# Two transformer layers on eight cores: another written order for the last block, from its down-projection to its store

## The chip, the cores and the metric

The kernel runs on all 8 cores of one Trainium2 chip. Each core computes one of the eight sequences of the input; the cores exchange nothing. The metric is the device time of the slowest core, in microseconds (us).

## What is computed

Cut from the reference; `x` has the shape (8, 4096, 1024), one slice of 4096 x 1024 for each core:

```python
x = x + sigmoid_attention(layernorm(x))            # layer 0: causal, 16 heads, K, Q, V are signed copies
n = layernorm(x)
x = x + (silu(n @ wg.T) * (n @ wu.T)) @ wd.T       # 1024 -> 3072 -> 1024, weights are int / 127
n = layernorm(x)
q, k, v = split(n @ W_qkv + b_qkv)                 # layer 1: one head, span of 256 keys
s = (q @ k.T) / 512 * band_mask                    # no softmax
x = x + layernorm_w_b(s @ v)
x_dq = clip(round(x * 127 / absmax_row), -128, 127) * absmax_row / 127
x = x + x_dq @ ternary.T * scale + bias            # 1024 -> 1024, weights -1, 0, 1
```

## The kernel before

A core works on 8 blocks of 512 tokens (4 tiles of 128). `Plan` makes one list of items, each a kind with a block and a number, and the five engine programs walk that same list: each issues its own part of an item and leaves out items that it has no part in. So the list fixes the order on every engine, and semaphores do the rest. Up to the last block the list is merged from streams by costs. Behind the gate and up products of the last block (`LAST`, 7), nothing else is left to merge with, and the list is what `last_items` writes out.

The kinds of the last block's end, with the lines of the profile of before:

- `y.n` (n 0 to 23): the down-projection, 8 matmuls of 128x512 (L929) with one weight load of 512 KB. `y.0` to `y.11` make the first pair of token tiles, `y.12` to `y.23` the second. VectorE adds the sums to `x` (L1289) behind `y.5`, `y.11`, `y.17`, `y.23`.
- `a2.i`, `b2.i`, `t2.i`: the norm of tile i: statistics (L1110 to L1115 on VectorE, the power -0.5 on GpSimd, L721), the normalised copy `xnt` (L1121), its transposes (L888) and their copy to `kl` (L1310). In `b2` GpSimd also adds the norm's bias to `x` (L742).
- `q.n`: a query feature of one pair of tiles (q.0 to q.7 the first, q.8 to q.15 the second), 8 matmuls of 128x256 (L974), evacuated by ScalarE to `h` (L826). `r.g`: the row of bias products of pair g (L985), evacuated by ScalarE to `srow` (L834).
- `v.i` and `v.(4+i)`: the two halves of the values of tile i, 8 matmuls and two loads each (L913), evacuated by VectorE to `vl` (L1345).
- `s.j`: band scores (L994, and L996 with `srow`), masked by VectorE (L1352). `o.(2i)`, `o.(2i+1)`: sums over the band for tile i (L1003), copied out by ScalarE (L844).
- `ap.i`, `bp.i`: the norm behind the attention and the addition to `x` (L1271, L1275). `a3.i`, `b3.i`, `c3.i`: the next norm (centred by ScalarE, L801; the rows' maximum on VectorE from L1138; the bias on GpSimd, L746) and the rounding to `xq` (L1156, L1161). I call `ap` to `c3` of a tile its chain.
- `t3.i`: transposes of `xq` (L888), copied by ScalarE to `fm` (L829). `z.i`, `z.(4+i)`: the ternary product of tile i, 8 matmuls and two loads each (L913), added to `x` by VectorE (L1358). `st.i`: the store of tile i (SyncE).

Weights come through a ring of five places of 512 KB (`WRING`); a load is issued by SyncE once the last matmul that reads its place is done, and SyncE issues in the order of the list, stores too. There are seven PSUM banks for the products here (F and S in the profile are three and four of them), each taken again once its last reader has freed it (`wait_free`). Scores wait for the row and the queries to be copied out, sums for the values of their tile, since the items `o` read `vl` and `fq`.

## Time and profile before

| | us |
|---|---|
| timed runs | 2448.73, 2453.15, 2641.69 |
| median of these | 2453.15 |
| the profiled execution's own time | 2446.07 |
| its span, first to last instruction of the slowest core (core 7) | 2444.2 |
| the last `y` run begins | 2302.1 |
| the eight spans | 2427.2 to 2444.2 |

Times in a profile count from the start of the span, on core 7. The execution's time is 1.9 us above the span. The one run of 2641.69 is of a disturbed execution and stays out of the comparison. TensorE (PE) is busy for 92% of the span; the part that the change touches is the last 142 us.

### The profile page before, as it was taken

What the parts mean: (1) busy time and instruction counts of PE and PEld (TensorE: products, weight loads), DVE (VectorE), ACT (ScalarE), POOL (GpSimd) and SP (SyncE); (2) the same over time, 40 slices, a digit from 0 to 9 for tenths busy, and PEclk for the clock granted to TensorE, in tenths of its full rate; (3) what the DMA queues carried; (4) which work ended last, traced back from release to release, by engine and by line L of the source; (5) the groups of instructions that cost most, each with busy time, mean ns of one, the idle gap of its engine ahead of it and who ended that gap; (6) DMA issues with size and microseconds to landing.
All of it is one profiled execution on the core that took longest, in us unless ns stands there. A gap on an engine that the chain in (4) does not pass through costs nothing.

```text
span 2444.2 us, 44828 instructions; the slowest of 8 cores (2427.2 to 2444.2 us)
## 1 busy us (share of the span) xinstructions
PE 2238.1 (92%) x13202; PEld 936.5 (38%) x13202; DVE 1225.1 (50%) x2307; ACT 1239.1 (51%) x1517; POOL 313.0 (13%) x327
## 2 busy tenths in 40 slices
PE   4888989998999899998999999999999999999976
PEld 1433334334443333333333344333333333344443
DVE  5543557534683547535475253652434631338455
ACT  3223235333554356555666656767668777642012
POOL 3110122102110201102010020110110100201022
PEclk9899989999999999999999999999999999899998
DMA  9998877785568843476235663346733355514664
GB/s 182 193 175 167 262 180 156 177 278 181 130 168 225 262 134 113 153 242 203 96 123 164 230 207 104 122 133 205 246 123 113 113 171 186 164 63 133 221 232 164
DMA packets 143633, 421.32 MB, mean 172 GB/s; under 512 B 15600, under 2 KB 27888, under 8 KB 143088
## 3 DMA queue, kind: packets, MB, share of 16 engines
q1 hardware_dynamic: 130272, 364.98, 46.4%
q0 software_dynamic: 13136, 53.48, 13.5%
q8 instruction: 124, 2.03, 0.4%
q14 instruction: 101, 0.83, 0.1%
HBM read 410.01 MB, written 58.72 MB: 192 GB/s over the span
## 4 chain that ended last, share of the span: by engine, by line
PE 74%; DVE 9%; DMA 8%; issue 6%; ACT 2%; POOL 1%; SPq 0%; DVEq 0%; ACTq 0%; POOLq 0%
PE F L903 20%; PE F L929 11%; PE S L864 10%; PE O L880 9%; PE F L913 8%; PE F L974 5%; DMA w<-wgu 3%; DMA w<-wb 2%; PE F L888 2%; PE S L903 2%; DMA wb<-w 2%; ACT at L785 2%; PE F L994 2%; PE F L893 1%; DVE st L1110 1%
## 5 line engine op out<-in xcount | busy, mean ns | idle before, releaser
L785 ACT ACTIVATE at<-S 128x1024 bf16<-128x1024 f32 (+3 forms) x1152 | 1034.1, 951 | 777.0 <-PE S L864 775.5
L903 PE MATMUL F<-fq,w 128*128 128x512 bf16 x2784 | 666.0, 384 | 25.3 <-DMA w<-wgu 20.2
L903 PEld LDWEIGHTS F<-fq,w 128*128 128x128 bf16 x2784 | 253.9, 98 | 389.6 <-issue 127.9
L929 PE MATMUL F<-w,h 128*128 128x512 bf16 x1440 | 343.3, 381 | 12.4 <-DMA w<-wb 9.4
L864 PE MATMUL S<-qh,kv 64*128 64x512 bf16 (+1 forms) x2240 | 332.9, 369 | 18.6 <-ACT at L785 11.1
L721 POOL TENSOR_TENSOR rs<-ve,half 128x1 f32<-128x1 f32 x160 | 105.3, 659 | 1640.3 <-DVE ve L1115 1632.5
L880 PE MATMUL O<-at,kv 128*64 128x512 bf16 (+1 forms) x2240 | 284.7, 374 | 10.1 <-DVE at L1245 8.2
L1335 DVE SCALAR_TENSOR_TENSOR sg<-F,sg 128x512 f32<-128x512 f32 x175 | 120.9, 691 | 277.1 <-ACT sg L816 272.5
L929 PEld LDWEIGHTS F<-w,h 128*128 128x128 bf16 x1440 | 129.5, 98 | 197.7 <-issue 65.4
L816 ACT ACTIVATE sg<-F 128x512 f32<-128x512 f32 x175 | 105.1, 600 | 158.7 <-PE F L903 151.2
L880 PEld LDWEIGHTS O<-at,kv 128*64 128x64 bf16 x2240 | 105.5, 110 | 180.2 <-issue 124.2
L864 PEld LDWEIGHTS S<-qh,kv 64*128 64x128 bf16 x2240 | 77.7, 94 | 249.0 <-issue 240.9
L1341 DVE TENSOR_TENSOR h<-sg,F 128x512 bf16<-128x512 f32 x173 | 118.6, 685 | 94.3 <-PE F L903 91.1
L1245 DVE TENSOR_TENSOR at<-at,tri 128x256 bf16<-128x256 bf16 x256 | 71.1, 290 | 126.6 <-ACT at L785 122.0
L974 PE MATMUL F<-kl,w 128*128 128x512 bf16 (+1 forms) x632 | 120.5, 342 | 13.9 <-DVE kl L1310 13.8
L913 PE MATMUL F<-w,fm 128*128 128x512 bf16 x472 | 116.2, 381 | 6.0 <-DVE fm L1310 3.2
L1345 DVE TENSOR_TENSOR vl<-F,c_bv 128x512 bf16<-128x512 f32 x59 | 40.8, 691 | 152.8 <-PE F L913 152.8
L1289 DVE SCALAR_TENSOR_TENSOR x<-F,x 128x512 f32<-128x512 f32 x60 | 41.2, 690 | 151.5 <-PE F L929 151.5
L913 PE MATMUL F<-w,kl 128*128 128x512 bf16 x472 | 113.6, 387 | 1.8 <-DMA w<-wb 1.8
L1110 DVE BATCH_NORM_STATS2 st<-x 128x6 f32<-128x512 f32 x132 | 90.8, 688 | 14.3 <-ACT x L844 11.2
L746 POOL TENSOR_TENSOR x<-x,c_bias 128x1024 f32<-128x1024 f32 x32 | 76.2, 2382 | 124.9 <-DVE h L1133 83.5
L1111 DVE BATCH_NORM_STATS2 st<-x 128x6 f32<-128x512 f32 x132 | 89.2, 676 | 0.0
(177 smaller groups left out, 1781.8 us busy)
## 6 DMA issues: line engine op xcount, KB each, us to landing
w<-wb SPq DMA_DIRECT2D x400, 512.0 KB, 4.5
kv<-kvd SPq DMA_DIRECT2D x280, 256.0 KB, 3.5
w<-wgu POOLq DMA_DIRECT2D x60, 512.0 KB, 9.6
w<-ad SPq DMA_DIRECT2D x36, 512.0 KB, 4.6
XOUT<-x SPq DMA_DIRECT2D x32, 512.0 KB, 5.4
x<-XIN SPq DMA_DIRECT2D x28, 512.0 KB, 7.2
wb<-w SPq DMA_DIRECT2D x28, 512.0 KB, 7.1
wb<-wd POOLq DMA_DIRECT2D x12, 512.0 KB, 42.7
```

What stands on the lines that cost most here:

```text
L721: e.tensor_tensor(out=G.rs[J % JOBS][:], in0=G.ve[J % JOBS][:], in1=G.half[:], op=ALU.pow).then_inc(G.lp, 1)
L785: a.activation(out=G.at[g % ATS][:, :, 0:n], in_=G.S[g % 2][:, :, 0:n], func=AF.Sigmoid, scale=0.5).then_inc(G.sa, 1)
L816: a.activation(out=G.sg[i % 2][:], in_=F[:], func=AF.Sigmoid, scale=1.0 / 127.0).then_inc(G.sd, 1)
L864: mm = t.matmul(G.S[g % 2][:, h, 0:512 - q0], keys[r, p % 4 * 128:p % 4 * 128 + 128], Q[r, q0:512], start=True, stop=True)
L880: mm = t.matmul(G.O[64 * h:64 * h + 64, q0:512], values[:, 64 * h:64 * h + 64], G.at[g % ATS][:, h, 0:512 - q0], start=p == 0, stop=p == 4 ...
L903: mm = t.matmul(G.F[u.bank][:], weights(load)[:, w0 + dc * 128:w0 + dc * 128 + 128], G.fq[:, dc, :], start=dc == 0, stop=dc == 7)
L913: mm = t.matmul(G.F[u.bank][:], tile(dc), weights(loads[dc // 4])[:, dc % 4 * 512:dc % 4 * 512 + 512], start=dc == 0, stop=dc == 7)
L929: mm = t.matmul(G.F[u.bank][:], G.h[:, h0:h0 + 128], weights(load)[:, j * 512:j * 512 + 512], start=n % 6 == 0 and j == 0, stop=n % 6 == 5 ...
L974: mm = t.matmul(G.F[u.bank][:, lo:hi], weights(load)[:, w0 + dc * 128:w0 + dc * 128 + 128], keys, start=dc == 0 and lo == 0, stop=dc == 7 ...
L1110: v.bn_stats(out=st[:, 0:6], in_=row[:, 0:512])
L1335: v.scalar_tensor_tensor(out=G.sg[i % 2][:], in0=F[:], scalar=1.0 / 127.0 / 127.0, in1=G.sg[i % 2][:], op0=ALU.mult, op1=ALU.mult).then_in ...
L1341: v.tensor_tensor(out=G.h[:, i * 512:(i + 1) * 512], in0=G.sg[i % 2][:], in1=F[:], op=ALU.mult).then_inc(freed, 1)
```

## The change

`last_items` becomes a list written out word by word, with the same items. Three things are moved: (1) in both pairs of tiles the row `r` and the values `v` stand elsewhere: `r.0` ahead of the queries, `v.0`, `v.4` ahead of the first scores, and `v.1`, `v.5`, `s.3` before and after `y.16`, ahead of the second pair's norm instead of behind it; in the second pair `v.2` and `v.6` stand between scores. (2) `t3.0`, the sums of tile 1, and the ternary product `z.0`, `z.4` stand around the transposes of the second norm, and tile 1's chain follows inside the queries. (3) At the end `z.1` and `z.5` stand apart, and the chains of tiles 2 and 3 are cut differently. Two waits of TensorE are added (for the copies of `t2` ahead of `r` and `v`), since these now come before the queries that had waited for them.

```diff
@@ def last_items():
-    return (y(0, 13) + norm(0) + y(13, 16) + t2(0) + half(0) + s(0, 1, 2) + v(0) + sums(0)
-            + y(16, 20) + chain(0) + y(20, 24) + norm(2) + v(1) + s(3) + sums(1) + turn(0) + rows(0) + t2(2) + half(1) + chain(1)
-            + s(4, 5, 6) + v(2) + sums(2) + turn(1) + s(7) + v(3) + sums(3) + [("bp", b, 2)] + rows(1) + [("a3", b, 2), ("bp", b, 3), ("b3", b, 2), ("c3", b, 2), ("a3", b, 3)]
-            + turn(2) + [("b3", b, 3), ("c3", b, 3)] + rows(2) + turn(3) + rows(3))
+    out = []
+    for word in """
+        y.0-12 a2.0 a2.1 b2.0 b2.1 y.13-15 t2.0 t2.1 r.0 q.0-7 v.0 v.4 s.0-2 v.1 o.0 o.1 ap.0
+        bp.0 a3.0 y.16 v.5 s.3 y.17-19 b3.0 c3.0 y.20-23 a2.2 a2.3 b2.2 b2.3 t3.0 o.2 o.3 z.0
+        t2.2 st.0 t2.3 z.4 q.8-12 ap.1 q.13 q.14 bp.1 a3.1 b3.1 c3.1 q.15 r.1 v.2 s.4 v.6 s.5
+        s.6 t3.1 s.7 o.4 o.5 ap.2 v.3 v.7 bp.2 o.6 o.7 a3.2 ap.3 z.1 b3.2 st.1 bp.3 c3.2 z.5
+        a3.3 t3.2 b3.3 c3.3 z.2 z.6 st.2 t3.3 z.3 z.7 st.3
+    """.split():
...
         elif kind == "r":
+            if b == LAST:
+                for n in (2 * i, 2 * i + 1):
+                    wait_freed(t, G, ("t2", b, n))
...
         elif kind == "v":
             if part[0] == 0:
+                wait_freed(t, G, ("t2", b, i % 4))
```

In the rows of the order below, a line number of the changed kernel is 4 lower than that of before (L925 for L929) for what stands ahead of the added waits. TensorE before, from the last matmuls of the first down-projection stretch's transposes on: two transposes, the queries (L974), the row (L985), three scores (L994, L996), the first values (L913), sums (L1003), and the down-projection again (L929):

```order
L888 MATMUL F<-idb,xnt 128x128 x8
...
L985 MATMUL S<-kl,wtk 32x256 x8
L994 MATMUL F<-h,kl 128x128 x8
...
L913 MATMUL S<-w,kl 128x512 x16
L1003 MATMUL F<-vl,fq 128x512 x3
L1003 MATMUL S<-vl,fq 128x512 x3
L929 MATMUL S<-w,h 128x512 x4
L929 MATMUL F<-w,h 128x512 x4
```

The same place now (L981 the row, L970 queries, L909 values, L990 scores, L999 sums, L925 down-projection):

```order
L981 MATMUL S<-kl,wtk 32x256 x8
L970 MATMUL F<-kl,w 128x256 x8
...
L909 MATMUL F<-w,kl 128x512 x8
L999 MATMUL S<-vl,fq 128x512 x3
L999 MATMUL F<-vl,fq 128x512 x3
L925 MATMUL S<-w,h 128x512 x4
L925 MATMUL F<-w,h 128x512 x4
L909 MATMUL S<-w,kl 128x512 x8
L990 MATMUL S<-h,kl 128x128 x8
```

The row has moved ahead of the queries, and values of tiles 0 and 1 stand ahead of the sums and between two steps of the down-projection.

TensorE before, around the second norm's transposes (`idb,xnt`), behind the last of the down-projection; `idb,xq` are the transposes of tile 0's rounded rows:

```order
L913 MATMUL S<-w,kl 128x512 x8
L913 MATMUL F<-w,kl 128x512 x8
L994 MATMUL S<-h,kl 128x128 x8
L996 MATMUL S<-srow,ones 128x128
L1003 MATMUL F<-vl,fq 128x512 x3
L1003 MATMUL S<-vl,fq 128x512 x3
L888 MATMUL F<-idb,xq 128x128 x8
L913 MATMUL S<-w,fm 128x512 x16
L888 MATMUL F<-idb,xnt 128x128 x8
L888 MATMUL S<-idb,xnt 128x128 x8
```

And now:

```order
L884 MATMUL F<-idb,xq 128x128 x8
L999 MATMUL S<-vl,fq 128x512 x6
L909 MATMUL F<-w,fm 128x512 x8
L884 MATMUL S<-idb,xnt 128x128 x8
L884 MATMUL F<-idb,xnt 128x128 x8
L909 MATMUL S<-w,fm 128x512 x8
```

The values and the score of tile 1 are gone from here, and the two halves of the ternary product lie on both sides of the transposes.

SyncE's transfers around the store of tile 0, before (the `ad` loads bring the queries' weights, the `wb` load the first of `v.2`):

```order
L687 DMA w<-ad 128x2048 x4
L697 DMA w<-wb 128x2048
L701 DMA XOUT<-x 128x1024
L697 DMA w<-wb 128x2048 x11
L701 DMA XOUT<-x 128x1024 x3
```

And now:

```order
L683 DMA w<-ad 128x2048 x3
L697 DMA XOUT<-x 128x1024
L683 DMA w<-ad 128x2048
L693 DMA w<-wb 128x2048 x11
L697 DMA XOUT<-x 128x1024
L693 DMA w<-wb 128x2048
L697 DMA XOUT<-x 128x1024 x2
```

The stores of tiles 0 and 1 have moved ahead of one load each.

## Rows read from the trace of the kernel before

**Rows 1.** The page: the span, and busy time by engine.

```profile
span 2444.2 us, 44828 instructions; the slowest of 8 cores (2427.2 to 2444.2 us)
...
PE 2238.1 (92%) x13202; PEld 936.5 (38%) x13202; DVE 1225.1 (50%) x2307; ACT 1239.1 (51%) x1517; POOL 313.0 (13%) x327
```

**Rows 2.** Stretches: us, busy PE, PEld, DVE, ACT, POOL, then granted clock, DMA share, GB/s.

```profile
2370.00:2375.00 5.00, 0.58 (x10) 0.43 (x8) 4.14 (x4) 0.00 (x0) 4.31 (x3) 1.00 0.79 311
2375.00:2379.50 4.50, 3.02 (x15) 1.49 (x14) 1.45 (x3) 2.22 (x3) 0.66 (x1) 0.55 0.12 47
2379.50:2384.30 4.80, 4.80 (x17) 1.88 (x18) 0.95 (x3) 0.00 (x0) 0.55 (x1) 0.72 0.16 14
...
2416.00:2426.00 10.00, 0.19 (x1) 0.00 (x0) 9.19 (x17) 1.15 (x1) 4.69 (x2) 0.69 0.44 167
...
2429.00:2435.00 6.00, 6.00 (x24) 2.43 (x22) 4.14 (x9) 0.47 (x1) 2.35 (x1) 0.63 0.00 0
```

**Rows 3.** The timeline of TensorE: start, duration, and in brackets the idle time before.

```profile
2341.82 0.61 PE L994 MATMUL F<-h,kl 128*128 128x128 bf16 x8 [0.85 <-ACT srow L834]
...
2344.32 3.62 PE L913 MATMUL S<-w,kl 128*128 128x512 bf16 x16
2349.10 0.81 PE L1003 MATMUL F<-vl,fq 128*128 128x512 bf16 x3 [1.16 <-DVE vl L1345]
...
2364.20 1.89 PE L913 MATMUL S<-w,kl 128*128 128x512 bf16 x8
2367.23 1.02 PE L913 MATMUL F<-w,kl 128*128 128x512 bf16 x4 [1.14 <-DMA w<-wb]
2368.95 1.02 PE L913 MATMUL F<-w,kl 128*128 128x512 bf16 x4 [0.69 <-DMA w<-wb]
...
2374.90 0.97 PE L1003 MATMUL F<-vl,fq 128*128 128x512 bf16 x3 [4.42 <-DVE fq L1352]
...
2386.93 1.03 PE L974 MATMUL F<-kl,w 128*128 128x256 bf16 x8 [1.60 <-DVE kl L1310]
...
2395.54 0.61 PE L994 MATMUL F<-h,kl 128*128 128x128 bf16 x8 [1.13 <-ACT srow L834]
...
2402.82 0.81 PE L1003 MATMUL F<-vl,fq 128*128 128x512 bf16 x3 [1.19 <-DVE vl L1345]
...
2426.30 1.01 PE L888 MATMUL S<-idb,xq 128*128 128x128 bf16 x8 [10.11 <-DVE xq L1161]
```

**Rows 4.** Weight loads issued in 2338.5:2339.5, in 2384.4:2385.2 and in 2285:2445.

```profile
DMA to landing us min/median/max: 5.0/5.0/5.0
...
DMA to landing us min/median/max: 5.9/6.7/7.6
...
DMA to landing us min/median/max: 3.3/5.1/8.1
```

**Rows 5.** The timeline of VectorE, the second pair's norm.

```profile
2365.42 0.68 DVE L1110 BATCH_NORM_STATS2 st<-x 128x6 f32<-128x512 f32 x1
...
2369.10 0.81 DVE L1121 TENSOR_SCALAR xnt<-x,mv,rs 128x1024 bf16<-128x1024 f32 x1
2370.42 2.75 DVE L1121 TENSOR_SCALAR xnt<-x,mv,rs 128x1024 bf16<-128x1024 f32 x1 [0.51 <-POOL rs L721]
```

**Rows 6.** The timeline of VectorE, from the last values to tile 2's rounding.

```profile
2408.78 0.69 DVE L1345 TENSOR_TENSOR vl<-F,c_bv 128x512 bf16<-128x512 f32 x1 [1.02 <-PE F L913]
2412.08 0.69 DVE L1110 BATCH_NORM_STATS2 st<-x 128x6 f32<-128x512 f32 x1 [2.61 <-ACT x L844]
...
2417.15 0.74 DVE L1358 SCALAR_TENSOR_TENSOR x<-F,inv,x 128x512 f32<-128x512 f32 x1
...
2425.35 0.69 DVE L1161 TENSOR_SCALAR xq<-x 128x1024 bf16<-128x1024 int32 x1 [0.17 <-DVE x L1156]
```

**Rows 7.** The timeline of GpSimd: a norm's bias and a ternary bias.

```profile
2370.29 2.33 POOL L742 TENSOR_TENSOR x<-x,c_lnb 128x1024 f32<-128x1024 f32 x1
...
2421.27 3.22 POOL L746 TENSOR_TENSOR x<-x,c_bias 128x1024 f32<-128x1024 f32 x1
```

More of the change, by code:

```diff
@@ L124, in last_items @@
 def last_items():
-    b = LAST
-    half = lambda g: ([("q", b, 8 * g + o) for o in range(8)] + [("r", b, g)])
-    v = lambda i: [("v", b, i), ("v", b, 4 + i)]
-    values = lambda g: [("v", b, 4 * h + 2 * g + k) for h in (0, 1) for k in (0, 1)]
-    sums = lambda i: [("o", b, 2 * i), ("o", b, 2 * i + 1), ("ap", b, i)]
-    chain = lambda i: [("bp", b, i), ("a3", b, i), ("b3", b, i), ("c3", b, i)]
-    turn = lambda i: [("t3", b, i)]
-    rows = lambda i: [("z", b, i), ("z", b, 4 + i), ("st", b, i)]
-    y = lambda lo, hi: [("y", b, n) for n in range(lo, hi)]
-    norm = lambda i: [("a2", b, i), ("a2", b, i + 1), ("b2", b, i), ("b2", b, i + 1)]
-    t2 = lambda i: [("t2", b, i), ("t2", b, i + 1)]
-    s = lambda *js: [("s", b, j) for j in js]
-    return (y(0, 13) + norm(0) + y(13, 16) + t2(0) + half(0) + s(0, 1, 2) + v(0) + sums(0)
-            + y(16, 20) + chain(0) + y(20, 24) + norm(2) + v(1) + s(3) + sums(1) + turn(0) + rows(0) + t2(2) + half(1) + chain(1)
-            + s(4, 5, 6) + v(2) + sums(2) + turn(1) + s(7) + v(3) + sums(3) + [("bp", b, 2)] + rows(1) + [("a3", b, 2), ("bp", b, 3), ("b3", b, 2), ("c3", b, 2), ("a3", b, 3)]
-            + turn(2) + [("b3", b, 3), ("c3", b, 3)] + rows(2) + turn(3) + rows(3))
+    out = []
[6 more added lines that the diff above has]
+    """.split():
+        kind, which = word.split(".")
+        ends = [int(n) for n in which.split("-")]
+        out += [(kind, LAST, i) for i in range(ends[0], ends[-1] + 1)]
+    return out
 def late_items(b):
```

## The prediction

> **What bounds the kernel now.** The page comes first: TensorE is busy for 92% of the span, and the other engines for at most half of it [rows 1], so time can come only out of TensorE's idle time and of its slow clock. Then the timeline of TensorE over the last 142 us, from the start of the last block's down-projection, since the list ahead of it is the same in both kernels. It shows how an idle time ends, and for whom the engine had waited. A first look at size: the idle times of the rows shown add up to 0.85 + 1.16 + 1.14 + 0.69 + 4.42 + 1.60 + 1.13 + 1.19 + 10.11 = 22.3 us [rows 3]. To these come shorter ones of the same kinds and the slow clock after the two long ones: in the two stretches behind 2375.0 the granted clock was 0.55 and 0.72, behind 2429.0 it was 0.63, where other rows have 1.00 [rows 2]; that is, TensorE ran a part of these at 1.2 instead of 2.4 GHz after it had been almost idle, 0.58 us of 5.0 and 0.19 us of 10.0 busy [rows 2]. So even an order without any wait would give some 35 us, 1.4% of the span. What the change can do lies inside that.
>
> I follow one number, the **lead**: how much earlier than before TensorE stands at the same amount of work done. Units: 16 matmuls of 128x512 take 3.62 us and 8 of them 1.89 [rows 3], so 8 take 1.73, and 0.16 us is the draining of the last, which the next group hides unless TensorE has to wait. Every wait removed gives its idle time and this 0.16. A query, 256 wide, takes half of 1.73, 0.87.
>
> **Up to the end of the down-projection.** With `r.0` ahead of the queries its copy by ScalarE is long done when the scores come: the wait of 0.85 goes. With `v.0` and `v.4` ahead of three scores, VectorE has these 2.5 us to copy them out before `o.0` needs them: 1.16 goes. `v.1` and `v.5` no longer stand directly behind steps that each use one load: before, the two halves of `v.5` waited for theirs, 1.14 and 0.69 [rows 3]. Now `v.1` has the scores ahead of it and `v.5` two sums and `y.16`; their loads are issued when `v.0` and `v.4` end, at about 2343 and 2345.5, and needed at 2348 to 2353.5, and a load took 5.1 us in the median [rows 4]. Sum removed: 3.84 + 4 x 0.15 = 4.4 us.
>
> What takes its place: `v.4` now comes 2.5 us earlier behind the queries, and its second load can be issued only when `q.5` has ended, at about 2339.4 (2339 before, plus the row that now stands ahead). The load issued there landed after 5.0 us [rows 4], at 2344.4, and is needed at 2343.5: a new wait of about 1.0 us with its draining. Bounds by the whole range of landings, 3.3 to 8.1 [rows 4]: 0 to 4.1; I take 1.0, the same load of the same place. The chain of tile 0 on VectorE (`bp.0`, `a3.0`) now stands ahead of the copying out of `v.5` and `s.3`; they are copied at about 2359 instead of 2355, but `o.2` wants them only after the down-projection, at 2367, so that costs nothing; were the sums placed ahead, it would be 4 us. The added waits for the copies of `t2` cost nothing either: `q.0` waited for both before. Lead at the end of the down-projection with `v.1`, `v.5` and `s.3` done: 4.4 - 1.0 = 3.4 us; TensorE ends `y.23` at 2367.0.
>
> **Around the second norm.** The path is now VectorE's. Before, from the statistics of tile 2 at 2365.42 to the end of tile 3's `xnt` at 2370.42 + 2.75 = 2373.17 it took 7.75 us [rows 5], and the values, whose copying stood behind that, came out only then: `o.2` waited 4.42 us, and with the smaller waits behind it the queries began at 2386.93 [rows 3]. After: the last sums of the down-projection are added at about 2367.7, so `xnt` of tile 3 ends at 2367.7 + 7.75 = 2375.5. TensorE has `t3.0`, `o.2`, `o.3` and `z.0` (4 us) until 2370.8, waits 1.6 us for `t2.2`, and then 2.8 us for `t2.3`, at 2375.85. `z.4` follows, 1.73 and the transposes' 0.45, which covers the two copies to `kl`; the queries begin at 2378.0. Lead: 8.9 us. In the same words: 4.42 + 1.60 and a shorter wait for `fm` are replaced by 4.4, the pair `z.0`, `z.4` is no longer at the slow clock, 4.8 us against 3.45 [rows 2], and 3.4 us of lead was there already.
>
> But nearly the same idle time is still there, 4.4 us of 5 between 2370.8 and 2375.85, so I expect the slow clock again, now on `z.4` and the first queries. Before it was on for about 7 us from 2375 on [rows 2], and work that takes 3.4 us at the full clock takes 6.8 there. That costs 3.4 where the work is dense, against about 2.5 before (already in the 8.9). Second, SyncE: `st.0` stands ahead of the last of the queries' loads, and waits until VectorE has added `z.4`. So this load goes out about 0.15 + 0.75 + 0.4 = 1.3 us later than it could, at 2379.4, behind a store. Next to the same store before, loads landed after 5.9 and 7.6 us [rows 4]; two loads issued close together otherwise land by 5.1. It is needed by `q.14`, at 2378.0 + 6 x 0.87 = 2383.2. With 5.1 us, the median of all, it lands at 2384.5: a wait of 1.3. With the slow clock `q.14` is due at about 2386.6 and the load at 2386.8, so the wait shrinks to some 0.2: the two costs don't add. Lead at `q.14`: 8.9 - 3.4 - 0.2 = 5.3; without the slow clock 8.9 - 1.3 = 7.6. I take the slow clock, since the trace has it after every almost idle stretch shown. Bounds: the load by 7.6 us instead of 5.1 costs 2.5 more.
>
> **The second pair.** `r.1` is followed by `v.2`, so the 1.13 for `srow` goes; `v.6` and two scores stand ahead of `o.4`, so the 1.19 for `vl` goes [rows 3]. With the draining: 2.6. Tile 1's chain is covered: it starts behind the copying of `z.4`, is done at about 2391, and `t3.1` comes at 2393. What it delays, `v.2`, `s.4`, `v.6`, is copied out before `o.4` at 2394, by less than 1 us of margin; cost taken as 0, at most 1. Lead 7.9. Behind that `v.3`, `v.7`, `o.6`, `o.7`, `z.1`, `z.5` and their loads are as before: lead 7.9.
>
> **The end.** Before, TensorE waited 10.11 us for `xq` of tile 2 [rows 3]. On VectorE the way there runs from the copy of `v.7` at 2408.78 to 2425.35 + 0.69 = 2426.04, 17.3 us, of which 2.61 us wait for the sums of tile 3, and 0.67 are the addition of `z.5` [rows 6]. After: `bp.2` and `a3.2` stand ahead of `ap.3` and fill that wait, and `z.5` stands behind `c3.2`. The way is 17.3 - 2.61 - 0.67 = 14.0 us: 3.2 us gained, and the idle time of TensorE is about 7 instead of 10. The bias of tile 2 on GpSimd now falls just ahead of `bp.3` instead of behind it. The row: a normalising copy that takes 0.81 alone took 2.75 [rows 5] beside a GpSimd addition that began 0.13 us earlier and lasted 2.33 [rows 7], and the two ended together but for 0.55; so these two engines don't overlap there. Here the addition would end between the moment at which `bp.3` wants to start and 1.0 us behind it (it lasted between 2.33 and 3.22 [rows 7]); I take 0.2. SyncE has `st.1` ahead of the last load of the ternary weights and waits for the addition of `z.5`, now behind `c3.2`: the load goes out 0.8 us after `t3.2` begins and lands 5.1 later, while the second half of `z.6` needs it 7 us after `t3.2` at the slow clock (no wait) and 4.5 us after it at the full clock (1.4 us), which is then hidden by tile 3's `xq`, which is due at about the same time. The last tile, `t3.3` to the end, is as before. Lead at the end: 7.9 + 3.2 - 0.2 = 10.9, say 11 us.
>
> A rule on this speaks against that part. The Trainium skill, page "SBUF — State Buffer", section "SBUF: two separate sides", says that VectorE and GpSimd share a pair of ports that one instruction holds to its end, where the VectorE one has two inputs in SBUF or runs in a two-port mode; `bp` has two such inputs. By that rule `bp.3` starts only when the bias is done; [rows 5, 7] agree for the copy. It would take the sum to 10.1 at the worst, inside the bounds above.
>
> **Sum.** 4.4 - 1.0 + 5.5 (8.9 less 3.4) - 3.4 - 0.2 + 2.6 + 3.2 - 0.2 = 10.9 us. Against the profiled execution's own 2446.07: 2435.1. The two undisturbed timed runs of before, 2448.73 and 2453.15, lie 2.7 and 7.1 above it; with their middle, 2450.9, the time is 2440.
>
> **Rivals.**
> (A) The loads give back more: `v.4` waits 3 to 4 us and `q.14` 2.5 more, by the upper landings of [rows 4]. For it: the share of the DMA was already 0.79 in places [rows 2], and values, down-projection and norm now draw 9 loads in 13 us. Against it: the same loads landed in 5 us before. Lead 5 to 7: 2445.
> (B) No slow clock around the second norm, because 0.6 us of transposes lie inside the idle time, and the load behind the store lands in time. Against it: 0.58 us of work in 5 us did not prevent it before [rows 2]. Lead 13.5: 2437.
> (C) The gain is not kept: what TensorE saves up to `q.14` turns into a wait for VectorE, whose order now has the chain of tile 1 ahead of the values of tile 2. That needs a chain 4 us later than worked out, as its centring on ScalarE queues behind queries. Lead 4 or less: 2448.
> (D) Slower: the ring of five places becomes the bound. Five loads take one landing and one use, so with the median of 5.1 a load comes every (5.1 + 1.73) / 5 = 1.37 us, and with 8.1 every 1.97. From `v.4` to `y.23`, 14 loads are used in 24.3 us, 1.74 each. At 8.1 that costs 14 x 0.23 = 3.2 us; the lead of 11 is used up only from a landing of about 10.9 us on, (24.3 + 11) / 14 x 5 - 1.73. No load there took over 8.1. With 12 us: 14 x 2.75 = 38.5, 14 us more, 2454.
>
> **How the numbers follow.** The forecast, a lead of 9 to 13, has 0.50; A 0.18, B 0.16, C 0.12, D 0.04. The range is from B's lead of 15 with the fastest of the three undisturbed times, 2446 - 15 = 2431, rounded down to 2430, to C's lead of 2 with 2453, so 2451; rounded to 2452. It leaves out D and the far ends. Faster by over 2% (49 us, about what a measurement of this kernel can tell from no change) can't be, since all waits and slow stretches of this part make 35; slower by as much would need D at landings of over 28 us. So 0.01, 0.98, 0.01.
>
> **What would show it.** After the first `t2` pair no wait for `srow`, and none for `vl` ahead of any sum of the first three tiles. A wait for a weight load of about 1 us inside `v.4`, none in `v.5`. `y.23` ends 3 to 4 us behind where it did, with `v.5` and `s.3` done. TensorE idle for 1.6 and 2.8 us before the two transposes of `xnt`, a granted clock below 1 after that, queries from 2378. A wait before `q.14` of 0 to 1.3 us. The last wait for `xq` of tile 2 is 7 us, and the span ends near 2433. I am wrong if `v.4` or `q.14` waits for over 3 us, if a sum still waits for its values, or if `bp.3` starts over 1 us after the work ahead of it.

## The result

| | before | changed |
|---|---|---|
| undisturbed timed runs | 2446.6, 2448.7, 2450.5, 2453.15 | 2437.6, 2441.4, 2442.2, 2443.7, 2443.9, 2445.0 |
| ratio of the times | 1 | 0.9976 [0.9966, 0.9987] |
| profiled execution, own time | 2446.07 | 2437.61 |
| its span (core 7) | 2444.2 | 2436.0 |

The changed kernel is faster by 0.24%, 5.9 us of 2450, with an interval from 3.2 to 8.3. The forecast was 10.9 us, and 2440 for the time; the median of the undisturbed runs is 2443.0. Medians over all executions (2521 and 2444) can't be compared, since half of those of before were disturbed.

A difference of 0.2% is smaller than what the untouched part varies by: from one core to another of the profiled execution, the last block's `y.0` begins anywhere from 2283 to 2302 us in the changed kernel, and from 2285 to 2302 in the one before. So I use a second measure, the **tail**: from the start of the last block's `y.0` to the end of the core's span, on each of the 8 cores of a profiled execution. Before, the eight tails were 141.6 to 145.2 us, mean 143.5; now 132.9 to 135.1, mean 134.2. The tail is 9.25 us shorter, and the two sets of eight lie over 6 us apart.

On core 7 the tail went from 142.1 to 134.4 us. TensorE there, changed kernel; start, duration, idle time before:

```profile
2331.17 0.61 PE L884 MATMUL F<-idb,xnt 128*128 128x128 bf16 x8 [1.38 <-DVE xnt L1121]
2332.82 0.62 PE L981 MATMUL S<-kl,wtk 128*32 128x256 bf16 x8 [1.05 <-DVE kl L1310]
2333.37 1.89 PE L970 MATMUL F<-kl,w 128*128 128x256 bf16 x8
...
2344.15 1.02 PE L909 MATMUL S<-w,kl 128*128 128x512 bf16 x4 [0.66 <-DMA w<-wb]
2345.43 1.02 PE L909 MATMUL S<-w,kl 128*128 128x512 bf16 x4 [0.25 <-DMA w<-wb]
...
2353.50 1.89 PE L909 MATMUL S<-w,kl 128*128 128x512 bf16 x8
...
2362.71 1.02 PE L925 MATMUL F<-w,h 128*128 128x512 bf16 x4 [1.44 <-DMA w<-wb]
...
2375.23 0.61 PE L884 MATMUL S<-idb,xnt 128*128 128x128 bf16 x8 [1.65 <-DVE xnt L1121]
2378.49 1.01 PE L884 MATMUL F<-idb,xnt 128*128 128x128 bf16 x8 [2.65 <-DVE xnt L1121]
2379.30 3.62 PE L909 MATMUL S<-w,fm 128*128 128x512 bf16 x8
...
2388.97 1.03 PE L970 MATMUL S<-kl,w 128*128 128x256 bf16 x8 [0.36 <-DMA w<-ad]
...
2393.64 0.61 PE L990 MATMUL F<-h,kl 128*128 128x128 bf16 x8 [0.60 <-ACT srow L830]
...
2405.33 0.81 PE L999 MATMUL S<-vl,fq 128*128 128x512 bf16 x3 [1.16 <-DVE vl L1345]
...
2418.65 1.01 PE L884 MATMUL F<-idb,xq 128*128 128x128 bf16 x8 [7.82 <-DVE xq L1161]
```

Of the waits of [rows 3] those for `vl` ahead of the first pair's sums, for the loads of `v.5` and for `fq` are gone; 10.11 became 7.82. Not foreseen are a load wait of 1.44 ahead of `y.20`, 0.60 left of the wait for `srow` ahead of `s.4`, and the first query's eight matmuls take 1.89 us, where a query takes 1.03 in [rows 3]. The granted clock says what these are (columns as in [rows 2]):

```profile
2332.60:2336.00 3.40, 3.18 (x21) 2.05 (x22) 0.00 (x0) 0.95 (x2) 0.81 (x1) 0.51 0.21 86
2341.00:2365.00 24.00, 21.61 (x125) 11.03 (x123) 13.60 (x26) 3.28 (x5) 3.44 (x3) 1.00 0.92 315
...
2379.00:2383.00 4.00, 4.00 (x15) 1.73 (x14) 1.19 (x2) 0.00 (x0) 1.74 (x1) 0.50 0.03 10
```

The third stretch is the slow clock that was forecast; the first is a second one. How long the third lasted, and what it fell on:

```profile
2376.90:2378.50 1.60, 0.01 (x1) 0.04 (x2) 1.60 (x2) 0.00 (x0) 0.90 (x2) 0.50 1.00 392
2378.50:2383.70 5.20, 5.20 (x21) 2.75 (x22) 2.28 (x4) 0.00 (x0) 2.24 (x1) 0.50 0.09 37
2383.70:2390.00 6.30, 5.94 (x55) 5.09 (x54) 5.09 (x9) 2.85 (x6) 0.55 (x1) 1.00 0.84 297
```

It lasted 6.8 us, as it did in the kernel before (2375.4 to 2382.2), but its first 1.6 us fell into TensorE's wait. Six of the other seven cores had it for only 3.4 us, one for 6.8; in the kernel before four had it for 6.8 and four for 10.2. The middle stretch of the fence above it shows the DMA at 0.92 and 315 GB/s, where in the kernel before the same 24 us had 0.80 and 261:

```profile
2341.00:2365.00 24.00, 22.02 (x117) 11.05 (x118) 13.74 (x26) 2.91 (x5) 3.45 (x3) 1.00 0.80 261
```

The two loads issued in 2355.4:2356.3 of the changed kernel, and all in 2285:2437:

```profile
DMA to landing us min/median/max: 7.0/7.4/7.9
...
DMA to landing us min/median/max: 3.5/5.4/7.9
```

### The profile page after: what moved, and what is told of

It reads as the page before. It is cut to its first block, busy times and chain, and to the rows that moved or that the text cites. A ratio compares the mean times of both kernels' runs of the same rounds, so it can differ in the third digit from the quotient of the medians.

```text
span 2436.0 us, 44896 instructions; the slowest of 8 cores (2417.8 to 2436.0 us)
## 1 busy us (share of the span) xinstructions
PE 2238.6 (92%) x13202; PEld 937.4 (38%) x13202; DVE 1225.4 (50%) x2307; ACT 1239.2 (51%) x1517; POOL 310.7 (13%) x327
## 4 chain that ended last, share of the span: by engine, by line
PE 75%; DVE 9%; DMA 7%; issue 6%; ACT 2%; POOL 1%; DVEq 0%; SPq 0%; ACTq 0%; POOLq 0%
PE F L899 20%; PE F L925 12%; PE S L860 10%; PE O L876 9%; PE F L909 8%; PE F L970 5%; DMA w<-wgu 4%; PE F L884 2%; PE S L899 2%; DMA wb<-w 2%; ACT at L781 2%; DMA w<-wb 2%; DVE st L1110 1%; PE F L990 1%; PE F L889 1%
## 5 line engine op out<-in xcount | busy, mean ns | idle before, releaser
L925 PE MATMUL F<-w,h 128*128 128x512 bf16 x1440 | 342.3, 381 | 13.5 <-DMA w<-wb 10.7
L925 PEld LDWEIGHTS F<-w,h 128*128 128x128 bf16 x1440 | 129.4, 98 | 198.0 <-issue 64.8
L1341 DVE TENSOR_TENSOR h<-sg,F 128x512 bf16<-128x512 f32 x173 | 118.5, 685 | 94.6 <-PE F L899 91.5
L970 PE MATMUL F<-kl,w 128*128 128x512 bf16 (+1 forms) x632 | 123.5, 348 | 13.2 <-DVE kl L1310 13.2
L909 PE MATMUL F<-w,fm 128*128 128x512 bf16 x472 | 116.3, 382 | 4.9 <-DVE fm L1310 3.2
L909 PE MATMUL F<-w,kl 128*128 128x512 bf16 x472 | 112.1, 384 | 0.1
L742 POOL TENSOR_TENSOR x<-x,c_bias 128x1024 f32<-128x1024 f32 x32 | 75.3, 2354 | 118.7 <-DVE h L1133 82.9
```

The lines of the kernel that those rows point to most:

```text
L909: mm = t.matmul(G.F[u.bank][:], tile(dc), weights(loads[dc // 4])[:, dc % 4 * 512:dc % 4 * 512 + 512], start=dc == 0, stop=dc == 7)
L925: mm = t.matmul(G.F[u.bank][:], G.h[:, h0:h0 + 128], weights(load)[:, j * 512:j * 512 + 512], start=n % 6 == 0 and j == 0, stop=n % 6 == 5 ...
L970: mm = t.matmul(G.F[u.bank][:, lo:hi], weights(load)[:, w0 + dc * 128:w0 + dc * 128 + 128], keys, start=dc == 0 and lo == 0, stop=dc == 7 ...
L1341: v.tensor_tensor(out=G.h[:, i * 512:(i + 1) * 512], in0=G.sg[i % 2][:], in1=F[:], op=ALU.mult).then_inc(freed, 1)
```

## The experiments

Shared numbers first, all in us from the start of `y.0`, the mean of 8 cores of a profiled execution. Points: down-projection with `v.5` and `s.3` done (ends without the draining of the last matmul, here and at `v.7`); start of `q.8`; start of `r.1`; end of `v.7`; start of the last pair's first transposes; end.

| kernel | down-proj. | q.8 | r.1 | v.7 | t3.2 | tail | timed ratio to before |
|---|---|---|---|---|---|---|---|
| before | 68.8 | 86.0 | 93.1 | 107.6 | 125.4 | 143.5 | |
| changed | 67.8 | 80.5 | 89.2 | 101.7 | 116.4 | 134.2 | 0.9976 |
| e7 before, six places | 66.6 | 85.0 | 92.1 | 106.6 | 124.4 | 142.5 | 0.9940 |
| e1 changed, six places | 65.5 | 78.5 | 86.1 | 99.5 | 114.1 | 131.7 | 0.9892 |
| e2 stores moved | 67.8 | 80.6 | 87.9 | 101.6 | 116.3 | 133.8 | 0.9947 |
| e6 stores and q.15, r.1 | 67.3 | 80.1 | 87.6 | 101.9 | 116.6 | 133.9 | 0.9957 |
| e3 unread matmuls, cores 0 to 5 | 67.3 | 78.4 | 87.5 | 100.0 | 114.6 | 132.3 | 0.9954 |
| e4 v.1, v.5 put back | 63.6 | 81.6 | 91.0 | 103.8 | 118.5 | 136.5 | 0.9946 |
| e11 r.0 amid the queries | 67.8 | 80.5 | 89.3 | 101.9 | 116.5 | 134.5 | 0.9968 |
| e13 only r.0 moved | 63.9 | 87.4 | 94.5 | 109.0 | 126.8 | 144.9 | one run |
| e8 all together | 64.5 | 75.3 | 82.4 | 96.3 | 110.8 | 128.8 | 0.9879 |
| e12 e8 and first clock | 63.8 | 74.7 | 81.7 | 95.4 | 110.0 | 128.2 | 0.9886 |

(In e4 and e13 the first column holds the down-projection without `v.1`, `v.5`, `s.3`, or those at another place, and is not to be compared.)

**How sure the timing is.** The changed kernel again (e5, e10), and the kernel before against itself (e9):

> The changed kernel itself, once more, against the one before. Its eight profiled tails (from the start of the last block's down-projection to the end) were shorter by 9.25 us in the mean, the timed ratio was 0.9976. If the ratio differs from the tails only because the unchanged part in front varies from execution to execution and core to core, the tails are 134 us again within 0.7, and the ratio comes out between 0.994 and 0.998, nearer to 0.9962 (9.25 of 2449) than to 0.9976. If the timed gain is really smaller than the tail's, it is 0.9976 again.

> The kernel before against itself, to see how far a ratio of two equal kernels lies from 1. The changed kernel came out at 0.9976 once and at 0.9954 in the repeat, with profiled tails of 134.2 and 134.1 us. If such a step of 0.002 is what the measurement does by itself, this ratio is off 1 by 0.001 to 0.003 and the tails are 143.5 us again within 0.7; if the measurement is good to 0.001, it is within 0.001 of 1, and the step needs another reason.

> The changed kernel a third time. By the tails (9.3 us shorter of 2449) 0.9962; by the first timing 0.9976; by the second 0.9954. Tails 134.1 within 0.5.

Measured: 0.9954 [0.9935, 0.9972], then 1.0010 [0.9997, 1.0024] for before against itself, then 0.9968 [0.9954, 0.9982]. The gains of the three timings of the changed kernel are 5.9, 11.3 and 7.8 us, mean 8.3. The tails scatter less: 134.2, 134.1, 134.2 for the changed kernel, 143.5 and 143.2 for before, 134.5 and 133.8 for the kernel of e11 and e14. The null timing came out at 0.1% off 1, with 1 inside its interval; but the three timings of one kernel lie up to 5.4 us apart, so a single one can't carry a difference of 2 us. The tail, which came again within 0.1 to 0.7 us, can. Only one profiled execution stands behind each of the rows e1 to e4, e6 to e8, e12 and e13, so a tail's difference under 0.7 us decides nothing.

**Theory: the loads take what the order gives (e1, e7).** A sixth place in the ring. To make room, e1 leaves out the tile of the norm's bias and adds the ternary layer's in its place (both are zeros here); e7 keeps all and holds the two bias rows in bf16.

```diff
-WRING = 5
+WRING = 6
```

> The changed kernel with six places for weights instead of five. To make room, the norm's bias (all zeros in this input) is not loaded and the ternary layer's bias, also zeros, is added in its place. Two theories on the waits for weight loads that the changed kernel has between the first queries and the end of the down-projection (0.7 to 2.3 us of idle time, by core). Ring: the place is given back too late, so a load goes out too late; with one place more each load goes out about 1.7 us earlier in the part before the values, where the DMA share was 0.41, and these waits go to under 0.4 us on every core, the down-projection ends 1 to 2 us earlier (68 us behind its start before, 66 to 67 now), and the wait for the last queries' load goes from 1.3 to under 0.4 us. Bandwidth: the engines deliver a load every 1.65 us at 315 GB/s, where 9 loads are wanted in 13 us; a sixth place helps once by one load (1.65 us) at most, waits of over 0.7 us stay on half of the cores and landing times grow by over 1 us. For the time of the whole: unknown by 0.3%, since the ring serves the whole kernel.

> The kernel before with six places for weights, the two bias rows kept in bf16 to make room. If five places cost only the changed order, the tail of before is nearly the same (143.5 less the 1.0 to 1.7 us of its waits for loads, 142), and the changed order with six places (131.65) is ahead of it by 10.3 to 10.9 us, as forecast, instead of 9.25 with five. For the whole kernel six places in the changed order gave 0.9892 of before; if that is the ring and not the order, this gives 0.992 to 0.994.

The ratios are 0.9892 [0.9863, 0.9921] and 0.9940 [0.9926, 0.9955]. TensorE's waits for loads in the tail shrink from 4.4 us (mean over cores) to 0.3, and in before from 2.15 to 0.3, though as many bytes are moved. It was the number of places, not bandwidth: e1's slowest core moved 331 GB/s from 2338 to 2368, more than the 315 above. In that core `v.4` and `y.20` (2357.01) follow without idle time, and the next waits are of other kinds:

```profile
2340.64 1.89 PE L909 MATMUL S<-w,kl 128*128 128x512 bf16 x8
...
2357.01 1.02 PE L925 MATMUL F<-w,h 128*128 128x512 bf16 x4
...
2387.95 0.61 PE L990 MATMUL F<-h,kl 128*128 128x128 bf16 x8 [0.88 <-ACT srow L830]
...
2412.62 1.01 PE L884 MATMUL F<-idb,xq 128*128 128x128 bf16 x8 [8.41 <-DVE xq L1161]
```

With six places in both, the order is worth 142.5 - 131.7 = 10.8 us; with five, 9.25. So the ring of five costs the change 1.6 us, or somewhat more: in e7 the bf16 rows shorten GpSimd's bias additions from 2.34 to 2.12 us and VectorE's normalising copy beside them from 2.75 to 2.54, and the slow clock at the first queries came on 2 cores instead of 4, all of which helps e7 alone. Most of what six places give in time lies ahead of the tail (e7: 14.7 us in time, 1.0 in the tail), where no order was changed. The lead at the end of the down-projection is the same small 1.1 us with six places (66.6 - 65.5) as with five (1.0), although load waits are then only 0.3 and 0.1 us. There the waits for `srow` and `vl`, 2.0 us, are gained, and the clock at the first queries takes 1.4 back (row and queries 9.2 instead of 7.9 us), so loads are not all of what is missing; more on the clock below.

**The load behind the store, and what hides behind it (e2, e6).** e2 puts `st.0` behind `q.9` and `st.1` behind `z.5`; e6 also lets `q.15` and `r.1` pass the rest of tile 1's chain (the diff is e6's).

```diff
-        t2.2 st.0 t2.3 z.4 q.8-12 ap.1 q.13 q.14 bp.1 a3.1 b3.1 c3.1 q.15 r.1 v.2 s.4 v.6 s.5
-        s.6 t3.1 s.7 o.4 o.5 ap.2 v.3 v.7 bp.2 o.6 o.7 a3.2 ap.3 z.1 b3.2 st.1 bp.3 c3.2 z.5
+        t2.2 t2.3 z.4 q.8 q.9 st.0 q.10-12 ap.1 q.13 q.14 bp.1 a3.1 q.15 r.1 b3.1 c3.1 v.2 s.4 v.6 s.5
+        s.6 t3.1 s.7 o.4 o.5 ap.2 v.3 v.7 bp.2 o.6 o.7 a3.2 ap.3 z.1 b3.2 bp.3 c3.2 z.5 st.1
```

> The changed kernel with the two stores moved back behind the loads that they stand ahead of: the store of tile 0 behind the second query of the second pair, that of tile 1 behind the addition of z.5 and the last ternary load's place in the list. Theory that the store ahead of the load makes the wait at q.14 (0.4 to 2.6 us, mean 1.4 over the cores): it goes to under 0.4 us in the mean, the stretch from q.8 to r.1 goes from a mean of 8.7 us to 7.5, and the tail ends 1 us earlier. Rival, that the load is late by bandwidth alone or by the late addition of z.4: the wait stays within 0.4 us of what it was.

> The changed kernel with the two stores moved back (as in the run with the stores alone) and q.15 and r.1 put ahead of b3.1 and c3.1 in the list, so that ScalarE copies the last query and the row out before it centres tile 1. Moving the stores alone took the wait for the load at q.14 away (8.7 to 7.4 us from q.8 to r.1), but the wait for srow grew to 0.8 to 1.6 us. If that wait is the centring of tile 1 ahead of the row's copy on ScalarE, it is gone here, and the last values end 1.2 us earlier than with the stores alone (101.6 us behind the start of the down-projection), at 100.4, and the tail is 132.6. Rival: the wait only moves to tile 1's xq or the scores' copies, and the tail stays at 133.8.

Ratios 0.9947 [0.9919, 0.9975] and 0.9957 [0.9943, 0.9971]. In e2 the queries `q.8` to `q.15` take 7.35 instead of 8.7 us, so the wait for the load at `q.14` was 1.35 us in the mean, not 0.2. But `r.1` to `v.7` grows from 12.5 to 13.7: the scores wait for `srow` instead. e2, slowest core:

```profile
2401.46 0.61 PE L990 MATMUL F<-h,kl 128*128 128x128 bf16 x8 [1.15 <-ACT srow L830]
```

The cause stands on ScalarE, here in the changed kernel: tile 1's centring (L797) lies ahead of the copies of `q.15` and of the row, and waits for VectorE's statistics.

```profile
2390.10 0.47 ACT L822 ACTIVATE h<-S,cq 128x256 bf16<-128x256 f32 x1 [0.92 <-PE S L970]
2391.51 1.15 ACT L797 ACTIVATE x<-x,mv 128x1024 f32<-128x1024 f32 x1 [0.94 <-DVE mv L1113]
2392.57 0.46 ACT L822 ACTIVATE h<-F,cq 128x256 bf16<-128x256 f32 x1
2392.93 0.47 ACT L830 ACTIVATE srow<-S,bcol 128x256 bf16<-128x256 f32 x1
```

e6 takes `q.15` and the row ahead of `b3.1` and `c3.1`, and the wait moves once more, to loads at `v.2` and `v.6`:

```profile
2391.95 1.02 PE L909 MATMUL S<-w,kl 128*128 128x512 bf16 x4 [0.98 <-DMA w<-wb]
2394.12 1.86 PE L909 MATMUL S<-w,kl 128*128 128x512 bf16 x4 [1.15 <-DMA w<-wb]
```

Both tails gain 0.3 to 0.4 us of 1.35, less than repeats differ by. In the mean over the cores, e6's waits for loads at `v.6` are 1.5 us (0.1 in the changed kernel). So between `z.4` and `v.7` two paths, the loads and ScalarE's copies behind VectorE's statistics, lie within 1 to 1.5 us of each other.

**The slow clock (e3, e11, e13, e12).** e3 puts matmuls whose result nobody reads ahead of the waits of `t2.2` and `t2.3`:

```diff
+            if kind == "t2" and b == LAST and i > 1:
+                wait_free(t, G, u)
+                for n in range({2: 7, 3: 11}[i]):
+                    t.matmul(G.F[u.bank][:], G.idb[:], G.at[0][:, 0, :], start=True, stop=True)
```

> The changed kernel with 7 and 11 matmuls of 128x512 added that read a constant tile and whose results nobody reads, ahead of the waits for the two transposes of the second norm's xnt (1.65 and 2.65 us idle). If the slow clock behind these waits is what makes z.4 and the first queries slow, the granted clock there is 1.00 and the stretch from the end of the down-projection to r.1 loses 2 to 3 us (a mean of 21.4 before), up to 0.5 us of it given back as a longer wait at q.14. Rival: the clock is low there for another reason, or the added matmuls delay the transposes; then the stretch is the same within 0.5 us, or longer.

Ratio 0.9954 [0.9929, 0.9980]. On cores 0 to 5 the mean tail is 132.3 us, 1.9 less; on cores 6 and 7 the granted clock was 0.81 from 2346 us on, for some 70 us, and matmuls took 1.2 times as long, so I leave these out. The clock stays full, `z.4` takes 1.89 instead of 3.62 us, and `q.8` starts 2.1 us earlier. The load at `q.14` takes a little of it back: that wait is 1.2 to 2.3 us, mean 1.6, where it was 1.35, and from `q.8` to `r.1` it takes 9.1 instead of 8.7. Core 2:

```profile
2374.66 1.67 PE L1033 MATMUL S<-at,idb 128*128 128x512 bf16 x7
2376.48 0.61 PE L884 MATMUL S<-idb,xnt 128*128 128x128 bf16 x8
2376.93 2.54 PE L1033 MATMUL F<-at,idb 128*128 128x512 bf16 x11
2379.76 0.61 PE L884 MATMUL F<-idb,xnt 128*128 128x128 bf16 x8 [0.30 <-DVE xnt L1125]
2380.20 1.89 PE L909 MATMUL S<-w,fm 128*128 128x512 bf16 x8
...
2388.53 1.03 PE L970 MATMUL S<-kl,w 128*128 128x256 bf16 x8 [1.20 <-DMA w<-ad]
```

The slow clock at the **first** queries was no part of the forecast. Row and eight queries take 7.5 to 7.7 us at the full clock and 8.9 to 9.3 with this slow stretch. On how many cores of the profiled executions it came:

| order at the first queries | idle ahead of `t2.1` | slow cores |
|---|---|---|
| as before (before, e9) | 1.38 | 8 of 16 |
| as before, bf16 rows (e7) | 1.16 | 2 of 8 |
| as before, `r.0` ahead (e13) | 1.38 | 8 of 8 |
| changed, `r.0` ahead (three times, e1 to e4, e6) | 1.38 | 64 of 64 |
| changed, `r.0` ahead, bf16 rows (e8) | 1.16 | 4 of 8 |
| changed, `r.0` amid (e11, e14) | 1.38 | 14 of 16 |
| changed, `r.0` amid, bf16 rows, that idle time filled (e12) | none | 0 of 8 |

The runs with bf16 rows have six places in the ring, but so has e1, which is among the 64. e11 puts the row amid the queries (diff); e13 is the kernel before with `r.0` ahead of `q.0` and its wait for the copies of `t2`, and nothing else.

```diff
-        y.0-12 a2.0 a2.1 b2.0 b2.1 y.13-15 t2.0 t2.1 r.0 q.0-7 v.0 v.4 s.0-2 v.1 o.0 o.1 ap.0
+        y.0-12 a2.0 a2.1 b2.0 b2.1 y.13-15 t2.0 t2.1 q.0-3 r.0 q.4-7 v.0 v.4 s.0-2 v.1 o.0 o.1 ap.0
```

> The changed kernel with r.0 between q.3 and q.4 instead of ahead of the queries. In all profiles of orders with r.0 ahead, the nine items of the row and the queries took 8.7 to 9.4 us on nearly every core, with the first two or three queries at the slow clock; in the kernel before, with the row behind the queries, 7.48 on half of the cores and 9.15 on the other half. If the row's small matmuls (0.40 us) next to the idle time of the first transposes are what lets the clock fall everywhere, it is 7.5 again on about half of the cores (mean 8.3 or less), and the tail is shorter by up to 0.8 us less what the loads give back: 133.3 to 134. Rival: the slow clock has to do with what comes later or before in the change, and it stays at 9.2 on all cores.

> The kernel before with one part of the change alone: r.0 ahead of the first queries (with its wait for the transposes' copies). Two things are read from the profile. The wait of the first scores for srow (0.85 us) goes, by the prediction 1.0 us with its draining. And the clock: if r.0 ahead makes the slow clock on the first queries certain, the row and the eight queries take 8.7 to 9.4 us on all eight cores, and the tail is 143.5 less 1.0 plus 0.8, 143.3; if it has nothing to do with it, about half of the cores are at 7.5 and the tail is 142.5.

e13: all 8 cores have the slow stretch (9.1 to 9.3 us), where the old order had it on 8 of 16 with the same idle time ahead, so the row's place has part in it. It is not enough by itself: in e8, `r.0` stands ahead too, and core 0 goes on at the full clock behind an idle time of 1.16 us:

```profile
2310.49 0.61 PE L884 MATMUL F<-idb,xnt 128*128 128x128 bf16 x8 [1.16 <-DVE xnt L1125]
2312.15 0.40 PE L981 MATMUL S<-kl,wtk 128*32 128x256 bf16 x8 [1.05 <-DVE kl L1314]
2312.68 1.03 PE L970 MATMUL F<-kl,w 128*128 128x256 bf16 x8
```

And the wait for `srow` is not gained by the row's place: in e13 TensorE waits for the last query's copy instead. e13, core 7:

```profile
2316.95 0.40 PE L985 MATMUL S<-kl,wtk 128*32 128x256 bf16 x8 [1.05 <-DVE kl L1313]
2317.39 1.58 PE L974 MATMUL F<-kl,w 128*128 128x256 bf16 x8
2318.77 3.07 PE L974 MATMUL S<-kl,w 128*128 128x256 bf16 x16
...
2327.30 0.61 PE L994 MATMUL F<-h,kl 128*128 128x128 bf16 x8 [1.09 <-ACT h L826]
```

The tail is 144.9, 1.4 us longer than before: moving the row alone loses, and it is the values ahead of the scores that cover both copies. The simple reading, that the small matmuls of the row prolong the weak stretch behind the wait, falls with e11: with four queries ahead of the row 7 of 8 cores are still slow, in a first execution and in a second (e14), whose expectation was:

> The changed kernel with r.0 between q.3 and q.4, one look more. The first look had the row and queries at 9.1 to 9.3 us on seven of eight cores. If that was chance, about half of the cores are at 7.4 here; if the slow clock there has another cause in the changed order, it is seven or eight again.

e12 fills the wait ahead of `t2.1` with six matmuls of the kind of e3, and there all 8 cores take 7.6 us, where e8, without them, had 4 of 8 slow. So the idle time ahead has part in it as well, by its length in the table and by its filling; each of these counts but the largest rests on one or two executions. Why queries in the old order escape on half of the cores, and with the row four queries behind on only 2 of 16, stays open.

**Values back behind the second norm (e4).**

```diff
-        y.0-12 a2.0 a2.1 b2.0 b2.1 y.13-15 t2.0 t2.1 r.0 q.0-7 v.0 v.4 s.0-2 v.1 o.0 o.1 ap.0
-        bp.0 a3.0 y.16 v.5 s.3 y.17-19 b3.0 c3.0 y.20-23 a2.2 a2.3 b2.2 b2.3 t3.0 o.2 o.3 z.0
+        y.0-12 a2.0 a2.1 b2.0 b2.1 y.13-15 t2.0 t2.1 r.0 q.0-7 v.0 v.4 s.0-2 o.0 o.1 ap.0
+        bp.0 a3.0 y.16-19 b3.0 c3.0 y.20-23 a2.2 a2.3 b2.2 b2.3 v.1 v.5 s.3 t3.0 o.2 o.3 z.0
```

> The changed kernel with v.1, v.5 and s.3 put back behind the second pair's norm, as before the change; all else stays changed. If the gain of the change lies in copying these values out ahead of the norm on VectorE, o.2 waits 4 to 5 us again and the tail is 4 us longer than the changed kernel's (134.2 in the mean over the cores). If most of it was given back by the weight loads in the down-projection, the waits for loads ahead of y.23 go to under 0.3 us and the tail is at most 2 us longer.

Ratio 0.9946 [0.9926, 0.9966]: in time not to be told from the changed kernel; the tail is 2.3 us longer, 136.5. `o.2` waits again, since on VectorE the copies of the values stand behind the norm; core 0:

```profile
2377.50 1.44 PE L999 MATMUL S<-vl,fq 128*128 128x512 bf16 x3 [4.17 <-DVE fq L1352]
```

Neither branch of the expectation came out whole. The load waits ahead of `y.17` to `y.20`, 1.05 us in the mean in the changed kernel (0.7 in each of its repeats), are gone on every core; those at `v.4` stay (0.85), and 1.3 is back at `v.5`, as before. With `v.1` gone from between `s.2` and `o.0`, `o.0` waits 0.8 us for the masked scores, a wait that neither kernel had. The place of the values ahead of the norm, this cover with it, is worth 2.3 us of the 9.25.

**All together (e8, e12).** e8 is the changed kernel with six places, e6's order and e3's matmuls; e12 adds e11's row and six matmuls ahead of `t2.1`. As in e7, the room comes from two constant tiles held in bf16:

```diff
-        self.con = {n: sb("c_" + n, [128, w], F32) for n, w in cols.items()}
+        self.con = {n: sb("c_" + n, [128, w], BF16 if n in ("lnb", "bias") else F32) for n, w in cols.items()}
```

> The changed kernel with all that helped: six places for weights with the two bias rows in bf16, the stores moved back, q.15 and r.1 ahead of tile 1's rounding, and the 7 and 11 unread matmuls that keep the clock up. If the gains add, the tail is 131.65 (six places) less 2 for the clock, less 1 for srow: 128.6, and the whole 0.988. If VectorE's chains bound the second pair, what is gained up to the last values stays, since from the last values to the end VectorE alone sets the 32 us; then the tail is that of the last values' end plus 32.2.

> The kernel with everything (128.76 us of tail, 0.9879) with r.0 between q.3 and q.4 and six unread matmuls more, ahead of the wait for the second transposes of the first norm. If the slow clock there is what is left, the row and the queries take 7.5 us on all cores (mean 8.4 before) and the tail is 127.9; if VectorE's chains take over, it stays at 128.5 or more.

Ratios 0.9879 [0.9863, 0.9895] and 0.9886 [0.9856, 0.9917], the median of e8 is 2419.3 us: 1.2% faster than before and 0.9% faster than the changed kernel, the fastest here. Between the two the time decides nothing; e12's tail is 0.6 us shorter, which is within what repeats differ by. Against the changed kernel's 134.2, e8's tail gains 5.4 us, of which up to 0.4 (an estimate, 0.22 at each of the two norms) comes of the bf16 rows. The end of e8's slowest core is the same wait as ever:

```profile
2400.17 1.01 PE L884 MATMUL F<-idb,xq 128*128 128x128 bf16 x8 [8.32 <-DVE xq L1165]
```

## Where the prediction held and where not

The sign held, and so did the claim of no change over 2%. The size did not: 10.9 us forecast, 5.9 [3.2, 8.3] timed, 8.3 in the mean of three timings, 9.25 in the tail. The untouched front, which varies by more than the change gives, is what I take to separate the timed gains from the tail's; the 1.65 us between 10.9 and 9.25 are errors of the working, by its steps:

| step | forecast lead gained | measured (tail, mean of cores) |
|---|---|---|
| up to the end of the down-projection | 3.4 | 1.0 |
| around the second norm, to `q.8` | 5.5, less 1.7 of slow clock | 4.5 |
| `q.8` to `r.1` | -1.7 slow clock, -0.2 load | -1.6 |
| second pair, to `v.7` | 2.6 | 2.0 |
| the end | 3.0 | 3.4 |

On core 7, from whose rows the forecast was worked out, the lead at the first of these points is only 0.1 us and at the end 7.7; in the kernel before it was one of the cores with the full clock at the first queries.

**Failed: "Up to the end of the down-projection", 3.4 forecast, 1.0 measured.** Three of its parts held: no wait for `srow` or `vl` there, 0.9 us of load waits around `v.4` (1.0 forecast), none in `v.5`. Two failed. First, that the loads give back no more than `v.4`'s 1.0: I followed each load of the moved values at 5.1 us, but not those of `y.17` to `y.20` behind them. `v.1` and `v.5` take two loads for each 8 matmuls, and with them ahead, the loads issued at 2355.5 and 2356.0 landed after 7.0 and 7.9 us, of 5.1 taken, and `y.20` waited 1.44. With `v.1` and `v.5` behind the norm (e4) these waits are gone, and with a sixth place (e1) nearly so (0.05 in the mean). Load waits over this stretch, 1.5 us before in the mean, are 1.95 now, where the working removed 1.1 net of them. That is rival A's mechanism at a place it did not name; D, the ring as a bound that makes the kernel slower, did not come. Second, the slow clock on the first queries, which costs (9.15 - 7.5) on the half of the cores that didn't have it: 0.8 us. Together these two are the 2.4 that are missing. And one reason given was wrong though its wait went: "With `r.0` ahead of the queries [...] the wait of 0.85 goes" credits the row's place, where e13 has 1.09 for the last query's copy instead; the values ahead of the scores take the wait away.

**Around the second norm** the waits came as worked out, 1.65 and 2.65 (1.6 and 2.8 forecast), and from `y.23` to `q.8` 12.7 us in the mean, 11.0 + 1.7 forecast. (The gain is 4.5 and not 3.8 because before took 0.6 longer there in the mean than on core 7.) VectorE's copy of tile 3 took 2.75 again. Rival B, no slow clock, is refuted by the granted 0.50. But the terms "- 3.4 - 0.2" for clock and load were both mis-sized. The working let 7 us of slow clock fall on work; six cores had it for 3.4 us, and on the other two the first 1.5 to 1.6 of its 6.8 us fell into the wait, so that it cost 2.1 us up to `q.8` (e3) and about 0.3 on the queries (e2 takes 7.35 us from `q.8` to `r.1` without a load wait, before 7.1), 2.4 in all. The load cost 1.35. Together that is 3.75 for 3.6: the sum fits by luck.

**The second pair** gave 2.0 of 2.6. The term "the 1.13 for `srow` goes" was mis-sized on core 7, where 0.60 is left; in the mean over the cores only 0.10 is left, 0.17 of new load waits stand at `v.2` and `v.6`, and the other 0.3 is about the draining that the working had counted. The `srow` wait is rival C's chain, VectorE's statistics and ScalarE's centring ahead of the row's copy; it took back no 7 us of lead as C had it, but it is why e2 and e6 gain so little. C, A and the forecast were not alternatives but each a part.

**The end** came as worked out: from the copy of `v.7` to the rounding of tile 2 VectorE has no idle time over 0.2 us, and `v.7` to `t3.2` went from 17.8 to 14.6 us, in every changed order of the experiments too (3.2 forecast). For the bias on GpSimd ahead of `bp.3` the forecast was 0.2, and 1.0 at the worst if `bp.3` starts only when the addition is done:

```profile
2412.05 2.34 POOL L742 TENSOR_TENSOR x<-x,c_bias 128x1024 f32<-128x1024 f32 x1
```

```profile
2404.89 1.27 DVE L1271 SCALAR_TENSOR_TENSOR x<-x,mv,c_lnw 128x1024 f32<-128x1024 f32 x1
...
2412.08 1.21 DVE L1138 TENSOR_REDUCE mx<-x 128x1 f32<-128x1024 f32 x1
...
2414.11 1.37 DVE L1271 SCALAR_TENSOR_TENSOR x<-x,mv,c_lnw 128x1024 f32<-128x1024 f32 x1
2415.58 1.28 DVE L1275 SCALAR_TENSOR_TENSOR x<-x,rs 128x1024 f32<-128x1024 f32 x1
...
2417.70 0.69 DVE L1161 TENSOR_SCALAR xq<-x 128x1024 bf16<-128x1024 int32 x1 [0.17 <-DVE x L1156]
```

`bp.3` (L1271) is recorded as 1.37 us, against 1.27 for the same line at tile 2: 0.1 us of cost, nearer to 0.2 than to 1.0, since the addition started beside the maximum (2412.08, one input, its usual 1.2 us) and not just ahead of `bp.3`, and ended 0.28 us into it, at 2414.39. The 0.1 is real: in e8 and e12 the addition ends 0.06 us into `bp.3`, and that takes 1.28 again. In the kernel before it was the other way round: the addition began 0.28 us behind the start of a `bp` (L1275) and took 3.22 [rows 7] instead of its 2.35, 0.9 us more, where 1.0 of the `bp` was left; VectorE's own time was unchanged:

```profile
2420.99 1.29 DVE L1275 SCALAR_TENSOR_TENSOR x<-x,rs 128x1024 f32<-128x1024 f32 x1
```

The rule of the Trainium skill ("SBUF — State Buffer", "SBUF: two separate sides"), that the one that starts first holds the shared ports to its end, agrees with that row; for `bp.3` it would give a wait of 0.28 us, and the trace shows 0.1.

## What to carry to other kernels

When items with two loads for each unit of work are moved together, follow the ring's issue-to-use distance for the items **behind** them too, with the landing time at the share that the stretch will then have, not with the median of the old order. Waits removed at one place don't add up where the next engine's chain ends within a microsecond of it: here two repairs of a 1.35 us wait gave 0.3 to 0.4, while all repairs together with a sixth place gave 5.4 in the tail. A slow clock costs only where work falls on it: look how much of it lies inside the wait. When a change is worth less than 0.5% of a program whose cores drift apart by 20 us, measure the stretch that it touches on all cores beside the timed ratio.

## What the runs showed of the hardware

- A load of 512 KB landed after 3.5 us at the least, 5.4 in the median, and at the most 7.9, in a stretch in which the core's DMA engines were busy for 0.92 and moved 315 GB/s; with one more place in the ring (e1) TensorE waited for loads 0.3 us in the whole tail instead of 4.4.
- A slow clock came on some cores and not on others in one execution of the same program (before: 4 of 8, 7.48 or 9.15 us for the same work). With 8 matmuls of 32 columns put ahead of the queries it came on 72 of 72 cores where 1.38 us of idle time stood ahead, and on 4 of 8 where it was 1.16 us (e8).
- Around waits of 1.65 and 2.65 us the granted clock was 0.50 for 3.4 us on six cores of one execution and for 6.8 on two. With 18 unread matmuls in these waits it stayed at 1.00 there (e3, cores 0 to 5).
- GpSimd's fp32 addition of 128x1024 took 3.22 us instead of 2.35 when it began 0.28 us behind a VectorE instruction with two inputs in SBUF; with one of its inputs in bf16 it took 2.12 (e7, e8).
- Cores 6 and 7 of e3 had a granted clock of 0.81 for some 70 us of the tail, and their matmuls took 1.2 times as long (2.27 instead of 1.89 us for 8 of 128x512), neither the full clock's durations nor double; the cause is open.
